# Attention between two feed-forward layers: tokens and queries of a batch made one batch ahead, in the score tiles' second banks

## The diff under test

Both halves of z and q of batch b+1 are made in batch b: z at tiles 0 and 1 and q at tiles 2 and 3 on PE, z copied at tiles 0 and 1 and q at 3 and 4 on ACT, z_lo at 1 and 2 and q_lo at 3 and 4 on DVE. They use PSUM banks 1 and 3, the second banks of the score tiles, which scores reach only from tile 4 on, and bank 5 for the first half of q; scores 4 and 5 wait for q_lo of the next batch. Batch 0 makes them at tiles 3 to 7, in banks 6 and 7. Statistics of batch b+2 are taken in batch b, and its normalise stands at tiles 6 and 7 in place of 4 and 5. `zn16` gets a third buffer. The second `finish` of a batch moves behind the first row maximum of the batch after the next, the first one from tile 4 to tile 3, and the fourth mix is divided over tiles 4 and 5.

```diff
--- before.py
+++ after.py
@@ -217,7 +217,9 @@
         oT = sb("oT", [P, GT])
 
         zn = sb("zn", [P, QT, D])
-        zn16 = sb("zn16", [P, UN, 2, QT, D], F16)
+        zn16_own = sb("zn16", [P, 2, 2, QT, D], F16)
+        zn16_wb = wb[:, 0].rearrange("p c n -> p (c n)")[:, 0:QT * D].bitcast(F16).rearrange("p (s t d) -> p s t d", s=2, t=QT)
+        zn16 = [zn16_own[:, 0], zn16_own[:, 1], zn16_wb]
         z_hi = sb("z_hi", [P, UN, S], F32R)
         z_lo = sb("z_lo", [P, UN, S], F32R)
 
@@ -246,7 +248,7 @@
         wT_ps = psum[:, 6, P:2 * P]
         v_ps = psum[:, 7, :]
         sc_ps = [psum[:, 0:2, :].rearrange("p a n -> p (a n)"), psum[:, 2:4, :].rearrange("p a n -> p (a n)")]
-        next_ps = psum[:, 5, :]
+        spare_ps = psum[:, 5, :]
         misc_ps = psum[:, 6, :]
 
         class RouteTiles:
@@ -266,8 +268,15 @@
 
         on_sb, on_ps = RouteTiles(rt_sb[:]), RouteTiles(v_ps)
 
-        q_ps, z_ps = psum[:, 1, :], psum[:, 3, :]
+        q_ps = psum[:, 1, :]
         u_ps = [psum[:, 7, :], psum[:, 4, :]]
+
+        def prep_ps(b, half):
+
+            if b == 1:
+                return (misc_ps, u_ps[0])[half], (misc_ps, u_ps[0])[half]
+            z_home = psum[:, 1 + 2 * half, :]
+            return z_home, spare_ps if half == 0 and b < B - 1 else z_home
 
         wt_ps = [psum[:, b, :] for b in (0, 1, 3, 4, 2)]
         N_SETS = len(wt_ps)
@@ -492,10 +501,11 @@
             def attention(start_behind):
                 A = AT
 
-                def z16_lo(b, u, half):
+                def z16_lo(b, half):
                     pool.wait_ge(A.z16hi_done, 2 * b + half + 1)
                     ts = slice(half * HQ, (half + 1) * HQ)
-                    nc.gpsimd.tensor_tensor(zn16[:, u, 1, ts, :], zn[:, ts, :], zn16[:, u, 0, ts, :], ALU.subtract).then_inc(A.z16lo_done, 1)
+                    z16 = zn16[b % 3]
+                    nc.gpsimd.tensor_tensor(z16[:, 1, ts, :], zn[:, ts, :], z16[:, 0, ts, :], ALU.subtract).then_inc(A.z16lo_done, 1)
 
                 def prob_lo(b, t):
                     pool.wait_ge(A.phi_done, QT * b + t + 1)
@@ -505,11 +515,15 @@
 
                 for b in range(B):
                     for t in range(QT):
-                        if t < 2:
-                            z16_lo(b, b % UN, t)
+                        if b == 0 and t < 2:
+                            z16_lo(b, t)
+                        if b == 0 and t == 2:
+                            attention_inv(1)
+                        if t == 5 and b + 2 < B:
+                            attention_inv(b + 2)
                         prob_lo(b, t)
-                        if t == 2 and b + 1 < B:
-                            attention_inv(b + 1)
+                        if t in ((2, 3) if b > 0 else (4, 5)) and b + 1 < B:
+                            z16_lo(b + 1, t % 2)
                         start_behind(b, t)
 
             start0, _, _, run0 = ffn(FF[0])
@@ -709,11 +723,11 @@
                     wait(sc, A.pT_in[t % PR], 16 * (2 * b + t // PR))
                     copy(prob16[:, t % PR, 0:t + 1, 0, :], prob[:, t % PF, 0:(t + 1) * P].rearrange("p (k n) -> p k n", n=P)).then_inc(A.phi_done, 1)
 
-                def z16_hi(b, u, half):
+                def z16_hi(b, half):
                     sc.wait_ge(A.zn_done, 2 * b + half + 1)
-                    wait(sc, A.mix_done, 4 * (b - 1))
+                    wait(sc, A.mix_done, 4 * (b - 2))
                     ts = slice(half * HQ, (half + 1) * HQ)
-                    copy(zn16[:, u, 0, ts, :], zn[:, ts, :]).then_inc(A.z16hi_done, 1)
+                    copy(zn16[b % 3][:, 0, ts, :], zn[:, ts, :]).then_inc(A.z16hi_done, 1)
 
                 def begin(k):
 
@@ -732,21 +746,22 @@
                                 close_ffn()
                             exp(b, t, u)
                             prob_hi(b, t)
-                            if t < 2:
-                                z16_hi(b, u, t)
                             if t == 0 and b == 0:
                                 q_hi_copy(b, u, 1, q_ps)
+                            if t < 2 and b == 0:
+                                z16_hi(b, t)
                             if t == 1 and b > 0:
                                 uT_copy(b - 1, 0)
-                                z_hi_copy(b, u, 1, z_ps)
-                            if t == 3 and b > 0:
-                                q_hi_copy(b, u, 1, q_ps)
                             if t == 6 and b > 0:
                                 uT_copy(b - 1, 1)
-                            if t == 6 and b + 1 < B:
-                                z_hi_copy(b + 1, 1 - u, 0, next_ps)
-                            if t == 7 and b + 1 < B:
-                                q_hi_copy(b + 1, 1 - u, 0, next_ps)
+                            if b + 1 < B:
+                                z_at, z16_at, q_at = ((0, 1), (2, 3), (3, 4)) if b > 0 else ((3, 4), (4, 5), (5, 6))
+                                if t in z_at:
+                                    z_hi_copy(b + 1, 1 - u, z_at.index(t), prep_ps(b + 1, z_at.index(t))[0])
+                                if t in q_at:
+                                    q_hi_copy(b + 1, 1 - u, q_at.index(t), prep_ps(b + 1, q_at.index(t))[1])
+                                if t in z16_at:
+                                    z16_hi(b + 1, z16_at.index(t))
                             if b >= B - UN:
                                 start_ffn((b - (B - UN)) * QT + t)
 
@@ -1165,7 +1180,7 @@
                     wait(v, A.zn_done, 2 * b)
                     norm_mean(A, b, a_bn, a_mv, QT, 0)
 
-                def normalise(b, u, half):
+                def normalise(b, half):
                     v.wait_ge(A.rstd_done, b + 1)
                     wait(v, A.t_done, 2 * (b - 1) + half + 1)
                     wait(v, A.z16lo_done, 2 * (b - 1) + half + 1)
@@ -1198,9 +1213,9 @@
                     if k == 3:
                         norm_eps(A, 0, a_mv, QT, 0, a_mv[:, :, 1], scale=Z_SCALE ** -2)
                     if k == 6:
-                        normalise(0, 0, 0)
+                        normalise(0, 0)
                     if k == 8:
-                        normalise(0, 0, 1)
+                        normalise(0, 1)
                     if k == 9:
                         z_lo_part(0, 0, 0, misc_ps)
                     if k == 12:
@@ -1216,31 +1231,38 @@
                             if t == 0 and b == 0:
                                 close_ffn()
                                 v.wait_ge(FF[0].res_done, NG)
-                            if t < 2 and b + 1 < B:
-                                stats(b + 1, t)
+                            if t == 0 and b > 1:
+                                finish(b - 2, u, 1)
+                            if t == 0 and b == 0:
+                                stats(1, 0)
+                                stats(1, 1)
                             if t == 1 and b == 0:
                                 q_lo_part(b, u, 1, q_ps)
-                            if t == 2 and b > 0:
-                                z_lo_part(b, u, 1, z_ps)
-                            if t == 2 and b + 1 < B:
-                                mean(b + 1)
-                                norm_eps(A, b + 1, a_mv, QT, 0, a_mv[:, :, 1], scale=Z_SCALE ** -2)
+                                mean(1)
+                                norm_eps(A, 1, a_mv, QT, 0, a_mv[:, :, 1], scale=Z_SCALE ** -2)
+                            if t in (2, 3) and b == 0:
+                                normalise(1, t - 2)
                             if t == 3 and b > 0:
-                                q_lo_part(b, u, 1, q_ps)
-                            if t == 4 and b > 0:
                                 finish(b - 1, 1 - u, 0)
-                            if t in (4, 5) and b + 1 < B:
-                                normalise(b + 1, 1 - u, t - 4)
-                            if t == 6 and b + 1 < B:
-                                z_lo_part(b + 1, 1 - u, 0, next_ps)
-                            if t == 7 and b + 1 < B:
-                                q_lo_part(b + 1, 1 - u, 0, next_ps)
-                            if t == 7 and b > 0:
-                                finish(b - 1, 1 - u, 1)
+                            if b + 1 < B:
+                                z_at, q_at = ((1, 2), (3, 4)) if b > 0 else ((4, 5), (6, 7))
+                                if t in z_at:
+                                    z_lo_part(b + 1, 1 - u, z_at.index(t), prep_ps(b + 1, z_at.index(t))[0])
+                                if t in q_at:
+                                    q_lo_part(b + 1, 1 - u, q_at.index(t), prep_ps(b + 1, q_at.index(t))[1])
+                            if b + 2 < B:
+                                if t in (2, 4):
+                                    stats(b + 2, t // 2 - 1)
+                                if t == 5:
+                                    mean(b + 2)
```

(87 more changed lines are left out.)

## The computation

```python
x = x + 0.5 * ffn(layernorm(x), Wg, bias_corr, W1, W2, Ws1, Ws2)   # 16 experts of width 64, routed, and a shared one
x = x + attention(layernorm(x), Qw, Kw, Vw)
x = x + 0.5 * ffn(layernorm(x), Wg, bias_corr, W1, W2, Ws1, Ws2)

def attention(x, Qw, Kw, Vw):                                      # causal, one head, per batch
    Q, K, V = x @ Qw, x @ Kw, x @ Vw
    scores = Q @ K.T / sqrt(128) + mask
    return softmax(scores) @ V
```

## Baseline

| | |
|---|---|
| time, median of 3 runs | 779.87 us (776.88 to 780.46) |
| profiled execution | 777.23 us, its span 775.3 us |
| attention, from the first to the last row maximum | 264.7 to 513.2 us |
| busy share of the span | PE 86%, DVE 76%, ACT 71%, POOL 69% |
| busy from 360 to 380 us | PE 12.32, DVE 12.51, ACT 10.12, POOL 10.20 of 20 us; granted PE clock 0.97 |
| busy from 380 to 400 us | PE 14.97, DVE 9.62, ACT 9.49, POOL 9.18 of 20 us; granted PE clock 0.76 |
| busy from 500 to 520 us | PE 15.77, DVE 16.59, ACT 11.24, POOL 10.52 of 20 us; granted PE clock 0.87 |

### Its profile

The page is one execution under the profiler, slowest core; times in us unless marked ns, Lnnn a source line. Parts: engine busy times, 40 slices in busy tenths (PEclk is TensorE's granted clock), DMA queues, the critical chain, the costliest instruction groups (busy, mean ns, idle before and its releaser), DMA issues.

```text
span 775.3 us, 15281 instructions
## 1 busy us (share of the span) xinstructions
PE 666.4 (86%) x3395; PEld 516.1 (67%) x3395; DVE 591.0 (76%) x2650; ACT 548.4 (71%) x1138; POOL 537.9 (69%) x427
## 2 busy tenths in 40 slices
PE   5789999999999868667686676766999999999997
PEld 4567777777777646546565565655777777777775
DVE  5999898898898756564665575894888988998863
ACT  3589988988987754644545554443888889889885
POOL 3488998988998564444345353541798999989885
PEclk9999999999999968987789877787999999999999
DMA  9767577577577053434445433276388687687673
GB/s 253 164 145 169 115 163 164 123 160 157 129 163 148 1 96 69 85 68 81 80 64 83 80 57 72 47 134 138 68 172 172 144 186 166 153 177 164 148 171 92
DMA packets 129306, 97.31 MB, mean 126 GB/s; under 512 B 80992, under 2 KB 94960, under 8 KB 129264
## 3 DMA queue, kind: packets, MB, share of 16 engines
q1 hardware_dynamic: 127056, 96.24, 60.0%
q10 hardware_dynamic: 2208, 0.59, 0.4%
HBM read 72.70 MB, written 5.24 MB: 101 GB/s over the span
## 4 chain that ended last, share of the span: by engine, by line
PE 25%; DVE 16%; issue 10%; DMA 7%; ACT 6%; POOL 2%; SPq 0%; DVEq 0%; POOLq 0%; ACTq 0%
PE psum L1272 6%; DMA wb<-scratch 6%; PE psum L1274 6%; PE psum L1273 6%; DVE raw_max L1155 4%; DVE zn L1173 2%; DMA scratch<-wT 1%; PE psum L1488 1%; PE psum L1489 1%; PE psum L1490 1%; DVE s_sb L1026 1%; DVE x_sb L1185 1%; ACT s_sb L526 1%; ACT z_hi L526 1%; ACT s_sb L704 1%
## 5 line engine op out<-in xcount | busy, mean ns | idle before, releaser
L416 POOL TENSOR_TENSOR shared_r<-shared,shared_r 128x512 fp32r<-128x512 f32 x256 | 326.7, 1297 | 66.6 <-ACT shared L596 64.6
L1026 DVE SCALAR_TENSOR_TENSOR s_sb<-psum,wb 128x512 f32<-128x512 f32 x256 | 175.3, 688 | 48.8 <-PE psum L1274 21.0
L595 ACT ACTIVATE shared_r<-s_sb 128x512 fp32r<-128x512 f32 x256 | 160.0, 625 | 45.4 <-DVE s_sb L1026 43.3
L596 ACT ACTIVATE shared<-s_sb 128x512 f32<-128x512 f32 x288 | 177.9, 619 | 18.8 <-DVE s_sb L1026 18.6
L503 POOL TENSOR_TENSOR shared<-s_sb,shared 128x128 f16<-128x128 f32 (+3 forms) x64 | 81.9, 1281 | 95.7 <-ACT shared L526 95.7
L1272 PE MATMUL psum<-x_hi,w_hi 128*128 128x512 f32 x288 | 128.7, 447 | 0.4 <-DVE s_sb L1026 0.4
L704 ACT ACTIVATE s_sb<-psum,nmax 128x128 f32<-128x128 f32 (+3 forms) x64 | 47.4, 741 | 113.0 <-DVE nmax L1158 113.0
L1272 PE MATMUL psum<-shared_r,w_hi 128*128 128x512 f32 x256 | 114.6, 448 | 1.2 <-POOL shared_r L416 1.1
L1273 PE MATMUL psum<-x_lo,w_hi 128*128 128x512 f32 x288 | 115.2, 400 | 0.0
L1274 PE MATMUL psum<-x_hi,w_lo 128*128 128x512 f32 x288 | 114.8, 398 | 0.0
L1273 PE MATMUL psum<-shared_r,w_hi 128*128 128x512 f32 x256 | 101.2, 395 | 0.0
(11 more groups left out here) (182 smaller groups left out, 1425.6 us busy)
## 6 DMA issues: line engine op xcount, KB each, us to landing
wb<-scratch SPq DMA_DIRECT2D x128, 512.0 KB, 8.2
out<-x_sb SPq DMA_DIRECT2D x16, 256.0 KB, 9.9
x_sb<-in_L_attn_x SPq DMA_DIRECT2D x4, 256.0 KB, 6.0
scratch<-wT SPq DMA_DIRECT2D x32, 32.0 KB, 1.9
w_raw<-in_L_ffn_W ACTq DMA_DIRECT2D x1, 512.0 KB, 5.5
w_raw<-in_L_ffn_W SPq DMA_DIRECT2D x1, 512.0 KB, 6.5
w_raw<-shared SPq DMA_TRANSPOSE x32, 2.8
wb<-shared SPq DMA_TRANSPOSE x32, 3.9
```

Source lines behind the costliest of these rows:

```text
L416: nc.gpsimd.tensor_tensor(g_lo[:, j % RING, :], g_f[:, j % RING, :], g_hi[:, j % RING, :].bitcast(F32), ALU.subtract).then_inc(F.glo_done, 1)
L595: nc.scalar.activation(g_hi[:, j % RING, :], s_sb[:, j % RING, :], ACT.Square)
L596: nc.scalar.activation(g_f[:, j % RING, :], s_sb[:, j % RING, :], ACT.Square).then_inc(F.sq_done, 1)
L1026: ins = nc.vector.scalar_tensor_tensor(s_, h_, 0.0, wb[:, u, c, :], ALU.max, ALU.mult)
```

## Measured

New time over old: 0.970, so faster.

The changed kernel takes 754.8 us (754.2 to 756.4) where the kernel before took 778.4 us (775.6 to 780.5): a ratio of 0.970, 95% interval 0.966 to 0.974. The profiled executions have spans of 752.5 and 775.3 us.

What follows compares the result with a forecast made beforehand. Attention was taken as bound by a chain crossing PE, DVE and ACT and by in-order engines, with no engine full. Five steps at 4 us and two at 2 us give 24 us, less about 1 us: 757 us, range 741 to 770.

Steps and rivals of the forecast that it cites:

- the division: Fourth mix divided over tiles 4 and 5: counted, with tighter use of the POOL power, as a loss of about 1 us.
- the ends: Two steps beside the second feed-forward's start, where DVE is busier: 2 us gained each; no charge was given for batch 0.
- the 1 us: Loss of about 1 us in all, for tighter use of the POOL power and the divided mix.
- the way to the other side: New waits at tiles 4 and 5, q_product and last mix ahead of scores cost 5 us a batch against 4.5: 786 us.
- the window of the waits: Seven and a half batches, over which PE waits 19.8 us for z_lo and 35.3 us for q_lo.
- The step between batches: Row maximum 7 to the next batch's row maximum 1: queries ready early cut 10.06 us to 5.5 us, 4.5 us gained.
- Tile 4: Score 4 waits behind exponential 3, q_hi and q_lo as before, only for the next batch's queries: little changes.
- Tile 5: Score 5 newly waits for exponential 4, 16-bit copy, q_hi and q_lo; normalise no longer stands there: 1.5 us charged.
- Tile 7 freed of z_lo: At tile 7, z_lo no longer stands ahead of it: perhaps 1 us gained.
- The sum of one batch: Step gain, tile 7 gain and tile 5 charge together: net 4 us gained per step, in five of seven steps.

## Afterwards

### Why the prediction was right, and where it was not

**The main cause.** The gain is an exchange of one wait for another, and the second is cheap only with the mix divided. The kernel before waited for queries on the path from one batch to the next; the changed one waits for them at tile 5 instead, and runs half a mix in that wait. In the mean of batches 1 to 5 the step from row maximum 7 to row maximum 1 of the next batch fell from 9.8 to 5.8 us, the stretch from row maximum 4 to 5 rose from 4.4 to 5.8 us. With the division taken back alone the kernel took 769.5 us, and with the division alone put into the kernel before 775.9 us beside 776.5: the change without its division is worth 1.0%, the division by itself nothing, both together 3.0%. With the two new waits removed in batches 1 to 5, the whole mix cost 4.2 us of attention where it cost 16.4 us with them.

What each part of the early preparation gives is less clear. With the first half of q alone made at tile 7 again the kernel took 758.3 us, only 3.5 us more, because the 4.7 us lost at each step met 3.1 us won at tile 4. Early tokens, the third buffer of `zn16` and the new places of `finish` were never taken back alone, so their shares stay open.

**The time.** 757 us with a range of 741 to 770 was forecast, faster at 0.90; 754.8 us was measured. That it came so near is in part luck: the terms for the division and for both ends of the attention were wrong, as said below, and those of the ends nearly cancel. Two figures do not come out as written: a loss of 5 us against a gain of 4.5 us over seven steps, with the 1 us, gives some 784 us and not the 786 of the way to the other side, and the window of the waits holds seven batches and not seven and a half. Neither enters the sum.

**The step between batches: right.** The prediction said that score 0 would no longer stand behind the exponential of tile 7, the copy of q and q_lo, which shortens the step by 4.5 us to 5.5 us. It shrank by 4.0 us, to 5.8. Putting the first half of q back at tile 7 lengthened the same step from 5.9 to 10.6 us in the five batches that were edited. About 0.7 us of the 4.0 come from the place of normalise, which holds back row maximum 7, where the step begins: with normalise at tiles 4 and 5 the step took 6.5 us, and the stretch ahead of it 1.0 us less. The mixes were counted as they are; that `values`, standing ahead of score 0, would wait for uT (17.1 us in seven waits) was not seen, and it is part of what remains.

**Tile 4: right that nothing is gained.** From row maximum 3 to 4 it took 5.2 us before and 5.5 us after. The wait for q_lo there costs the changed kernel about 3.1 us a batch: with the first half of q made at tile 7 again, score 4 does not wait for it and the stretch takes 2.4 us.

**Tile 5: right in size, for a reason that the prediction did not give.** It charged 1.5 us for the new wait; 1.4 us was measured, as a mean of 1.0 us in three batches and 2.0 us in two, where score 5 ran at a granted clock of 0.50. But that is the price with the mix divided. With it whole, the stretch from 4 to 5 takes 6.4 us, 0.6 us more than with it divided; from 5 to 7 it is 0.65 us more and in the next step 1.35 us more, together 2.4 us a batch. The prediction named the division once, as part of a loss of about 1 us. **This is the term that it had wrong**: the division is no loss and carries 14.7 of the 23.6 us. The way to the other side that it gave, that the new waits and the last mix in PE's order eat up the gain, points at what happens when the mix stays whole, but at 5 us a batch it was priced too high: even then the kernel is faster than before by 1.0%.

**Tile 7 freed of z_lo: about right in size.** 1 us was forecast. From 5 to 7 it gained 0.7 us, and from 1 to 3, where nothing was forecast, another 0.7 us. No run put z_lo back, so neither is shown to come from it.

**The sum of one batch: right.** 4.0 us were forecast, 3.6 us measured in batches 1 to 5: the step gave 0.5 us less than forecast and the tile 7 term 0.3 us less, tile 4 lost 0.3 us that was counted as nothing, and the stretch from 1 to 3 gave 0.7 us that was not forecast.

**The ends: wrong twice, and the errors nearly cancel.** For the two batches beside the second feed-forward the prediction counted 2 us each; they gave 6.2 and 5.0 us, 7.2 us more in all. And it charged nothing for batch 0, which now makes both halves for batch 1 and takes 7.9 us more. Of these, 4.7 us lie between row maxima 2 and 3 (6.2 us, 1.5 before), because normalise stands between them and waits 3.04 us for POOL's root, and 2.1 us between row maxima 6 and 7, where normalise now stands too and takes 4.85 us. The DVE timeline of the changed kernel at row maxima 2 and 3:

```profile
273.25 0.55 DVE L1170 TENSOR_REDUCE raw_max<-psum 128x1 f32<-128x384 f32 x1
273.84 0.15 DVE L1173 TENSOR_SCALAR nmax<-raw_max 128x1 f32<-128x1 f32 x1
277.03 1.69 DVE L1188 TENSOR_SCALAR zn<-x_sb,a_mv,a_rstd 128x128 f32<-128x128 f32 x4 [3.04 <-POOL a_rstd L408]
...
279.42 0.67 DVE L1170 TENSOR_REDUCE raw_max<-psum 128x1 f32<-128x512 f32 x1
```

No run here took the loss of batch 0 away, so its parts are read from the trace and not shown by an experiment; nor was it tried what made the last two batches gain more than the rest. With batch 0 at +7.9, batches 1 to 5 at -17.9 and the last two at -11.2 us the attention gives 21.1 us; 1.7 us more lie outside it. The phases around the attention took between 523.5 and 529.6 us in the eight profiled kernels, so this needs no cause in the change.

**Where the rest could go.** With both halves of q passed through the spare bank 5, one after the other, so that neither score 4 nor score 5 waits for the next q_lo, the kernel took 743.7 us. A batch took 2.1 us less: the stretches at tiles 4 and 5 shrank by 5.6 us and the step by 1.2 us, while 4.3 us returned from 5 to 7, where normalise stands ahead of row maximum 7.

### What to carry to other kernels

When a step is made earlier, its wait does not vanish but moves to the place where its buffer is needed; look there for what stands behind the wait in the engine's order, and split it so that a part can run inside. A division that is worth nothing in one schedule can be most of the gain in the next, so a change of two parts is judged by each part alone and both together. Count the first and the last passes of a pipeline by themselves: here the first moved by +7.9 us and the last two by -11.2 us, beside -17.9 us for the five between.

### What the runs showed of the hardware

**A long wait of PE can cost twice.** In the changed kernel with the mix whole the granted clock was 1.00 at score 4. PE then had no work for 4.00 us, and the clock was 0.50, which is 1.2 GHz of 2.4, for score 5 and for 2.4 us of mix behind it, 4.7 us together; then it was 1.00 again. This kernel in the view by windows (PE, PEld, DVE, ACT and POOL busy, granted clock, DMA share, GB/s):

```profile
400.00:403.90 3.90, 0.00 (x0) 0.00 (x0) 1.66 (x4) 2.11 (x4) 1.12 (x1) 0.74 0.31 58
404.00:406.30 2.30, 2.30 (x8) 1.93 (x9) 0.69 (x4) 0.00 (x0) 0.18 (x1) 0.50 0.43 82
406.30:408.70 2.40, 2.40 (x13) 1.71 (x12) 2.00 (x12) 1.06 (x3) 0.11 (x1) 0.50 0.35 65
408.80:411.40 2.60, 2.60 (x21) 2.21 (x20) 0.00 (x0) 0.67 (x1) 2.60 (x2) 1.00 0.00 0
```

And the changed kernel, in the first part of the mix and at score 5:

```profile
395.50:398.10 2.60, 2.60 (x14) 1.65 (x12) 0.98 (x2) 1.30 (x3) 0.00 (x0) 0.54 0.34 63
...
399.70:401.00 1.30, 1.30 (x8) 1.13 (x9) 0.70 (x4) 0.00 (x0) 0.19 (x1) 1.00 0.04 13
```

Here the clock was low in the mix, at 0.54, and high at score 5, though 1.56 us without work lie between. In batch 3 it was 0.50 in the mix and still 0.50 at score 5, behind 1.44 us without work. So the idle time just ahead of the score does not settle the level alone. The same score takes 2.4 us at the low level and 1.4 us at the high one. As two of batches 1 to 5 run it at the low level with the mix divided too, this makes 0.6 of the 2.4 us that the whole mix costs a batch; how much more of them the clock costs in the steps behind it, no run separates. The Trainium skill, "TensorE: Matmul & The Clock Gate", section "What's actually happening", says that the throttled state is the default and that activity releases it. The rows of the whole mix agree: low behind the 4.00 us, high again behind 4.7 us of work.

**DVE's normalise is slow beside POOL's work.** Its four pieces of 128x128 take 1.11 us when POOL is idle. In batch 0 of the changed kernel, from 289.03 us on, they took 4.85 us beside three operations of POOL. In the kernel with both halves of q through bank 5, DVE's timeline:

```profile
340.70 4.10 DVE L1193 TENSOR_SCALAR zn<-x_sb,a_mv,a_rstd 128x128 f32<-128x128 f32 x4 [0.57 <-POOL a_rstd L411]
344.72 1.21 DVE L1175 TENSOR_REDUCE raw_max<-psum 128x1 f32<-128x1024 f32 x1
345.96 0.15 DVE L1178 TENSOR_SCALAR nmax<-raw_max 128x1 f32<-128x1 f32 x1
346.08 1.11 DVE L1193 TENSOR_SCALAR zn<-x_sb,a_mv,a_rstd 128x128 f32<-128x128 f32 x4
```

POOL's timeline of the same kernel:

```profile
340.63 3.58 POOL L516 TENSOR_TENSOR shared<-s_sb,shared 128x768 f16<-128x768 f32 x2
```

POOL's two operations end at 344.21 and normalise at 344.80, 0.59 us later. Row maximum 7 stands behind it and starts at 344.72, so the 4.10 us are much of the 10.8 us from 5 to 7 there. Behind row maximum 7, with POOL idle, four pieces took 1.11 us. No run took POOL's work away alone. The Trainium skill, "SBUF — State Buffer", section "Who interferes with whom", says that a `tensor_scalar` of VectorE (DVE) can enter a mode that takes the pair of SBUF ports it shares with GpSimd (POOL), and that whichever engine issues first then holds the shared pair for its whole instruction, while the other blocks. The durations agree with that: POOL's first operation starts at 340.63, normalise at 340.70.
